# Where block 1's softmax reciprocals are laid out: DMAs through DRAM in place of GpSimd, TensorE and ScalarE

## The chip, the cores and the metric

The kernel runs on the 8 cores of one Trainium2 chip. The batch of 32 sequences is split, 4 to a core; each core has all the weights, and the cores exchange nothing. The metric is the device time in microseconds (us) of the slowest core.

## What is computed

Two transformer blocks in a row, in float32, on x of 100 tokens x 256 features per sequence, with a condition vector and a context of 361 tokens x 192 features. Cut to the shape of it:

```python
# block 0 (16 heads of 16), block 1 (16 heads of 64, rotary positions, exact gelu)
h = modulate(ln(x), cond);  x = x + attend(q(h), k(h), v(h)) @ W_o      # self attention, 100 keys
h = modulate(ln(x), cond);  x = x + attend(q(h), k(ctx), v(ctx)) @ W_co # context attention, 361 keys
h = modulate(ln(x), cond);  x = x + gelu(h @ W_1) @ W_2                 # MLP of 1024

def attend(q, k, v):                                                    # per head
    sim = q @ k.T * scale
    return softmax(sim) @ v                                             # softmax over the keys
```

The kernel computes exp(sim - max) with its row sum, multiplies by v first, and scales the result by 1/sum afterwards. The change concerns only how 1/sum is brought to where that scaling reads it.

## The kernel before

**Staging.** The attention of a core is cut into 160 groups, numbered in one list over both blocks (`Schedule.ORDER`). In a context attention a group is one head of one sequence. All engines walk the list in pairs of groups. For a pair TensorE (PE) writes the scores (`scores`, L1488), VectorE (DVE) takes the maxima (`maximum`, L1075), ScalarE (ACT) takes exponentials and their sums (`exponentials`, L1030), PE turns the exponentials round (`transposes`, L1505), DVE or ACT copies them out of PSUM (`copy_turned`, L1083 or L1040; the list `ACT_COPIES` names the pairs that ACT does), and four groups at a time PE multiplies them by the values (`values`, L1554). The groups of context attention in block 1 are 88 to 103 (sequence 0), then 112 to 159 (sequences 1, 2, 3). Each of these sequences has two **parts** of 8 heads; I write part (s, p).

**Dense steps.** All other work (projections, layer norms, rotary turns, MLP) is a set of steps such as `ck/1/2/3`: kind, block, sequence or pair of sequences, piece. `TIMETABLE` gives each a slot, the number of a group. `ENGINES` says which engines a kind runs on (L is PE, A ACT, D DVE, P GpSimd, called POOL in the profile). Each engine issues its share in the order of the slots and in nothing else: every engine is an in-order queue, and an instruction that waits holds all behind it. DVE's and POOL's share of a step that also runs on ACT stands one slot later unless the word ends in `!`.

**Reciprocals.** When the last group of a part is exponentiated, DVE takes 1/sum (`invert`, L1097): a tile `rinv` with queries on the partitions and 8 heads along the row. In a context attention it has 128 rows for 100 queries: rows 0 to 63 hold queries 0 to 63, rows 64 to 127 hold queries 36 to 99. The features, however, lie in PSUM (`features_out`, one bank) with the features of the heads on the partitions and the queries along the row. So 1/sum must be turned round and repeated over each head's 64 feature rows. Before, that takes three engines:

- step `r2` on POOL (L823): copies `rinv` 64 times over into `rinv_wide`, 128x512;
- step `n2` on PE (L1419): four 128x128 transposes of `rinv_wide` into a dense bank of PSUM;
- step `n2` on ACT (L929): copies that bank to the tile `inverse`, 128x400;
- step `n2` on DVE (L1211): features times `inverse`, the result to SBUF, from where `o2` projects it.

`values` of the next part's first four groups waits for that last product, as there is one bank for features. `r1`, `n1` do the same for self attention, and stay.

**SP.** SyncE issues the loads, also in one order with waits: after the context of sequences 0 and 1 it waits for the last MLP product of block 0, then loads a bias, `w1_f1`, `w1_f2`, and the context of sequences 2 and 3 (each when the one before is turned round, step `ct`), then stores the four results.

## Time and profile before

| | us |
|---|---|
| median of 3 runs | 434.48 (433.9 to 448.14) |
| the profiled execution's own time | 437.43 |
| span of its slowest core, which the profile shows | 435.3 |

| engine | busy, us | share of the span |
|---|---|---|
| TensorE matmul (PE) | 405.3 | 93% |
| TensorE weight load (PEld) | 326.1 | 75% |
| VectorE (DVE) | 305.7 | 70% |
| ScalarE (ACT) | 280.1 | 64% |
| GpSimd (POOL) | 200.7 | 46% |

The shares are means over the whole span: the first 60 us belong to loads and block 0's self attention, block 1's first scores come at about 165 us, and its context attention fills most of what follows 190 us. A matmul's end is modelled by the profile, so the distance from one group's start to the next one's start says better what a group costs than its printed duration. The eight cores lie between 432.1 and 435.3 us.

### The profile page before, as it was taken

How to read it: one execution, taken by the hardware profiler on the slowest of the kernel's cores; microseconds unless marked ns; L12 is line 12 of the kernel's file. 1: busy time of each engine (PE TensorE's matmuls, PEld its weight loads, DVE VectorE, ACT ScalarE, POOL GpSimd, SP SyncE). 2: the span in 40 equal slices, each digit the busy share in tenths (PEclk: the TensorE clock that was granted, in tenths of full speed). 3: DMA queues.
4: the chain of work that ended last, by engine and by line, in shares of the span. 5: the costliest groups of instructions: out<-in, count | busy, mean ns of one | idle time of the engine just before them, and what ended most of it. 6: DMA issues, size and time to landing. Idle time of an engine off the chain costs nothing.

```text
span 435.3 us, 11020 instructions; the slowest of 8 cores (432.1 to 435.3 us)
## 1 busy us (share of the span) xinstructions
PE 405.3 (93%) x4021; PEld 326.1 (75%) x4021; DVE 305.7 (70%) x722; ACT 280.1 (64%) x894; POOL 200.7 (46%) x234
## 2 busy tenths in 40 slices
PE   0999999988999989998999999999989999999997
PEld 0677776776878748886788886788878788888786
DVE  4357667658536657789882788788799986868631
ACT  1389877777855448675682844865953689846542
POOL 5003142625305954245844388575459536462210
PEclk9999999999999898999998999999999999999999
DMA  7990039521100300100000610000010000000000
GB/s 202 275 324 9 10 77 350 161 61 50 50 2 0 132 1 3 35 4 2 1 2 2 195 43 2 2 3 2 0 35 3 2 0 2 2 2 0 3 19 20
DMA packets 11064, 22.69 MB, mean 52 GB/s; under 512 B 4016, under 2 KB 7328, under 8 KB 9604
## 3 DMA queue, kind: packets, MB, share of 16 engines
q1 hardware_dynamic: 10448, 21.58, 16.4%
q8 instruction: 33, 0.54, 0.5%
q10 hardware_dynamic: 564, 0.41, 0.4%
q14 instruction: 19, 0.16, 0.1%
HBM read 21.58 MB, written 0.41 MB: 51 GB/s over the span
## 4 chain that ended last, share of the span: by engine, by line
PE 69%; DVE 17%; ACT 6%; issue 5%; DMA 2%; POOL 1%; SPq 0%; DVEq 0%; ACTq 0%; POOLq 0%
PE dense L1285 43%; PE attention L1488 11%; PE features_out L1554 5%; DVE arena L1075 5%; DVE arena L1083 4%; PE attention L1505 4%; ACT arena L1030 3%; DVE arena L1153 3%; DMA arena<-in_wada 2%; PE dense L1419 1%; PE dense L1361 1%; PE attention L1500 1%; PE dense L1292 1%; DVE arena L1155 1%; DVE kc L1232 1%
## 5 line engine op out<-in xcount | busy, mean ns | idle before, releaser
L1285 PE MATMUL dense<-arena 128*128 128x200 f32 (+7 forms) x832 | 189.1, 378 | 3.0 <-ACT arena L893 1.4
L1285 PEld LDWEIGHTS dense<-arena 128*128 128x128 f32 (+4 forms) x832 | 137.2, 184 | 32.9 <-issue 8.1
L1030 ACT ACTIVATE arena<-attention,arena 128x361 f32<-128x361 f32 (+1 forms) x256 | 113.0, 458 | 43.0 <-DVE arena L1075 42.6
L1075 DVE TENSOR_REDUCE arena<-attention 128x1 f32<-128x361 f32 (+1 forms) x160 | 78.8, 534 | 35.2 <-PE attention L1488 34.6
L806 POOL TENSOR_TENSOR arena<-arena 128x361 f32<-128x361 f32 (+1 forms) x56 | 60.6, 1082 | 56.4 <-DVE arena L1155 54.3
L807 POOL TENSOR_TENSOR arena<-arena 128x361 f32<-128x361 f32 (+1 forms) x56 | 60.4, 1078 | 4.4
L1488 PE MATMUL attention<-kc,q_split 64*128 64x362 f32 x384 | 49.2, 360 | 8.4 <-DVE arena L1083 5.7
L1030 ACT ACTIVATION_READ_ACCUMULATOR arena<-attention,arena 128x1 f32 (+1 forms) x256 | 53.2, 208 | 0.0
L1153 DVE TENSOR_TENSOR arena<-arena 128x361 f32<-128x361 f32 (+1 forms) x56 | 41.3, 738 | 14.5 <-ACT arena L869 11.1
L794 POOL TENSOR_TENSOR arena<-arena 100x1 f32<-100x1 f32 (+1 forms) x28 | 18.3, 654 | 70.3 <-DVE arena L1107 69.9
L1488 PEld LDWEIGHTS attention<-kc,q_split 64*128 64x128 f32 x384 | 29.9, 185 | 23.2 <-DVE arena L1083 11.5
L823 POOL COPY arena<-arena 100x512 f32<-100x512 f32 (+3 forms) x24 | 14.8, 616 | 68.7 <-DVE arena L1097 38.0
L1083 DVE COPY arena<-attention 128x600 f32<-128x600 f32 (+2 forms) x70 | 45.3, 666 | 1.3 <-PE attention L1505 1.2
L1554 PE MATMUL features_out<-arena 128*64 128x100 f32 (+5 forms) x1024 | 43.8, 256 | 0.2 <-issue 0.2
L869 ACT ACTIVATE arena<-dense 128x361 f32<-128x361 f32 (+1 forms) x56 | 27.2, 492 | 25.3 <-PE dense L1285 19.1
L1554 PEld LDWEIGHTS features_out<-arena 128*64 128x64 f32 (+5 forms) x1024 | 33.8, 124 | 11.6 <-issue 7.6
L1505 PEld LDWEIGHTS attention<-arena 64*128 64x128 f32 (+1 forms) x768 | 37.7, 156 | 3.7 <-ACT arena L1030 2.2
L1505 PE MATMUL attention<-arena 64*128 64x64 f32 (+1 forms) x768 | 38.4, 232 | 1.0 <-ACT arena L1030 0.8
L1219 DVE TENSOR_TENSOR arena<-dense,arena 100x256 f32<-100x256 f32 x40 | 16.8, 420 | 31.6 <-PE dense L1285 31.2
L1285 PE MATMUL dense<-ctx_split,ck_split 128*128 128x362 f32 x160 | 35.0, 350 | 0.0
L1285 PE MATMUL dense<-cv_split,ctx_split 128*128 128x512 f32 (+1 forms) x120 | 33.2, 410 | 0.6 <-ACT arena L869 0.6
L1155 DVE STREAM_SHUFFLE arena<-arena 128x361 f32<-128x361 f32 (+1 forms) x56 | 32.6, 581 | 0.0
(84 smaller groups left out, 465.0 us busy)
## 6 DMA issues: line engine op xcount, KB each, us to landing
arena<-in_w_f SPq DMA_DIRECT2D x4, 1024.0 KB, 13.0
arena<-in_ctxT SPq DMA_DIRECT2D x4, 270.8 KB, 8.1
arena<-in_wmod SPq DMA_DIRECT2D x1, 1024.0 KB, 10.5
arena<-in_wada SPq DMA_DIRECT2D x1, 1024.0 KB, 13.8
arena<-in_w_q SPq DMA_DIRECT2D x1, 1024.0 KB, 9.8
arena<-in_w_k SPq DMA_DIRECT2D x1, 1024.0 KB, 11.8
arena<-in_w_v SPq DMA_DIRECT2D x1, 1024.0 KB, 14.3
arena<-in_w_o SPq DMA_DIRECT2D x1, 1024.0 KB, 17.3
```

The costliest lines, as they stand in the source:

```text
L806: then_wait(nc.gpsimd.tensor_tensor(runs, runs, repeat(cos[:, 0:n], shape), ALU.mult))
L807: nc.gpsimd.tensor_tensor(dst, dst, swapped[:, ri % ROPE_SLOTS, 0:reps * n], ALU.add).then_inc(pool_done, 1)
L869: return nc.scalar.activation(dst, dense_bank(step)[:, 0:reps * n], ACT.Copy, scale=SCALE[1] if kind in ("q", "q2") else 1.0)
L1030: ins = nc.scalar.activation(prob[0:rows_, n % PROBS, k * keys:(k + 1) * keys], score_of(n)[0:rows_, k * keys:(k + 1) * keys], ACT.Exp, bi ...
L1075: nc.vector.tensor_reduce(negmax[0:rows_, n % ATTENTION_BANKS, 0:heads], score_of(n)[0:rows_, 0:heads * keys].rearrange("p (h k) -> p h k" ...
L1083: ins = nc.vector.tensor_copy(dst, src)
L1153: then_wait(nc.vector.tensor_tensor(sw.rearrange("p (r n) -> p r n", n=n), dst.rearrange("p (r n) -> p r n", n=n), repeat(sin[:, 0:n], [P, ...
L1155: return nc.vector.stream_shuffle(sw, sw, SWAP)
L1285: mm = nc.tensor.matmul(out_, stationary, moving, start=(n == 0), stop=(n == len(pairs) - 1))
L1488: mm = nc.tensor.matmul(acc, query, key, start=start, stop=stop)
L1505: mm = nc.tensor.transpose(turned_rows(n, t, half)[0:mn], prob[rows_, n % PROBS, m0:m0 + mn], ident[rows_, rows_])
L1554: mm = nc.tensor.matmul(acc, vals, probs, start=start, stop=stop)
```

## The change

For seven of the eight parts of block 1's context attention, all but (3, 1), the reciprocals take another way. `r2` is gone for them, and `n2` runs on DVE alone. SP does it: it waits for `rinv`, writes its 100 distinct queries x 8 heads into a DRAM tensor laid out head by head (two DMAs, of 64 and 36 rows), waits until both have landed, waits until `inverse` is free, and reads back two DMAs, each with the rows of four heads repeated over 64 partitions. DVE's product waits for these instead of for ACT. The reciprocal two parts later, which reuses the slot of `rinv`, waits for the writes instead of for POOL. The seven calls stand in SP's order between the loads of the contexts. Besides, `TIMETABLE` is written anew, and `ACT_COPIES` has 31 pairs instead of 26.

```diff
+SUM_SLOTS, INVERSE_SLOTS, INVERSE_PIECES = 2, 2, 2
+def spread_by_dma(step):
+    return step[:2] == ("n2", 1) and step[2:] != (SEQS - 1, PARTS[1] - 1)
+
 def engines_of(step):
+    if spread_by_dma(step):
+        return "D"
     return ENGINES.get(step[0]) or ENGINES[step[0], step[1]]
...
-   95: ks/1/0/4! cst/1/1/0 bias/0/3/2 ks/1/0/5 r2/1/0/0 q2/1/a/3 ck/1/0/6 t/0/b/2
+   95: nm/0/3/2 ks/1/0/4! ks/1/0/5 q2/1/a/3 ck/1/0/6! t/0/b/2
...
-  153: cv/1/3/5 n2/1/3/0
+  156: cv/1/3/4 n2/1/3/0 cv/1/3/5 st/1/2/2
...
-    20 24 30 34 38 46 52 72 74 76 86 88 90 92 94 96 112 114 116 122 128 132 140 142 150 156
+    14 20 24 28 30 34 38 44 52 60 72 74 76 82 86 88 90 92 96 100 114 122 124 126 128 130 132 138 142 150 154
...
+        inverse_rows = nc.dram_tensor("inverse_rows", [SEQS * PARTS[1], PART_HEADS[1], N], F32, kind="Internal").ap()
...
+                def spread_inverse(s, p):
+                    part = plan.part_at[1, "cross", s, p]
+                    k = through_dram.index(part)
+                    sp.wait_ge(rinv_ready, part + 1)
+                    for first, rows_ in ((0, slice(0, ROWTILE)), (ROWTILE, slice(P + ROWTILE - N, P))):
+                        by_query = inverse_rows[k, :, first:first + rows_.stop - rows_.start].rearrange("h q -> q h")
+                        sp.dma_start(by_query, rinv[rows_, part % SUM_SLOTS, 0:PART_HEADS[1]], allow_slow_non_contiguous=True).then_inc(inverse_stored, 16)
+                    sp.wait_ge(inverse_stored, INVERSE_PIECES * 16 * (k + 1))
+                    sp.wait_ge(dve_done, DVES[normalised(part - INVERSE_SLOTS)])
+                    for j in range(ROWTILES):
+                        row = inverse_rows[k, j]
+                        dst = inverse[row_tile(j), part % INVERSE_SLOTS].rearrange("p (c q) -> p c q", q=N)
+                        src = bass.AP(row.tensor, row.offset, [[0, ROWTILE], [ROWTILES * N, PART_HEADS[1] // ROWTILES], [1, N]])
+                        sp.dma_start(dst, src).then_inc(inverse_loaded, 16)
...
                 load_context1(1)
+                spread_inverse(0, 0)
...
                 load_context1(2)
+                spread_inverse(0, 1)
+                spread_inverse(1, 0)
                 load_context1(3)
+                for s, p in ((1, 1), (2, 0), (2, 1), (3, 0)):
+                    spread_inverse(s, p)
...
-                        if part:
-                            pool.wait_ge(dense_ready, LIN[normalised(part - 1)])
+                        before = [q for q in range(part) if q not in through_dram]
+                        if before:
+                            pool.wait_ge(dense_ready, LIN[normalised(before[-1])])
...
-                        dve.wait_ge(pool_done, POOLS[spread_out(part - SUM_SLOTS)])
+                        wait_spread(dve, part - SUM_SLOTS)
...
-                        dve.wait_ge(act_done, ACTS[step])
+                        if part in through_dram:
+                            dve.wait_ge(inverse_loaded, ROWTILES * 16 * (through_dram.index(part) + 1))
+                        else:
+                            dve.wait_ge(act_done, ACTS[step])
```

**DVE, from the reciprocal of part (1, 1) to its product** (L1075 and L1116 are the maxima, L1083 the copy of turned exponentials, L1211 and L1255 the product with the reciprocals; other lines are rotary turns, splits of queries and keys, layer norms). The twelve rows that end with the product, before; the reciprocal (L1097) stands three rows above them:

```order
L1155 STREAM_SHUFFLE arena<-arena 128x400 [waits dve_step]
L1224 TENSOR_TENSOR q_split<-arena,q_split 128x256 [waits act_done]
L1232 TENSOR_TENSOR kc_49<-arena,kc_49 128x361 [waits act_done]
L1102 BN_STATS arena<-arena 100x6 [waits dve_done]
L1105 BN_AGGR arena<-arena 100x2 [waits dve_step]
L1107 TENSOR_SCALAR arena<-arena 100x1 [waits dve_step]
L1075 TENSOR_REDUCE arena<-attention 128x1 [waits sc_ready] x2
L1153 TENSOR_TENSOR arena<-arena 128x361 [waits act_done,pool_done]
L1155 STREAM_SHUFFLE arena<-arena 128x361 [waits dve_step]
L1153 TENSOR_TENSOR arena<-arena 128x361 [waits act_done,pool_done]
L1155 STREAM_SHUFFLE arena<-arena 128x361 [waits dve_step]
L1211 TENSOR_TENSOR arena<-features_out,arena 128x4x100 [waits act_done,part_ready]
```

The twelve rows that end with the same product in the change; the reciprocal (L1138) stands two rows above them:

```order
L1194 TENSOR_TENSOR arena<-arena 128x400 [waits act_done,pool_done]
L1196 STREAM_SHUFFLE arena<-arena 128x400 [waits dve_step]
L1268 TENSOR_TENSOR q_split<-arena,q_split 128x256 [waits act_done]
L1194 TENSOR_TENSOR arena<-arena 128x361 [waits act_done,pool_done]
L1196 STREAM_SHUFFLE arena<-arena 128x361 [waits dve_step]
L1276 TENSOR_TENSOR kc_49<-arena,kc_49 128x361 [waits act_done]
L1116 TENSOR_REDUCE arena<-attention 128x1 [waits sc_ready] x2
L1194 TENSOR_TENSOR arena<-arena 128x361 [waits act_done,pool_done]
L1196 STREAM_SHUFFLE arena<-arena 128x361 [waits dve_step]
L1194 TENSOR_TENSOR arena<-arena 128x400 [waits act_done,pool_done]
L1196 STREAM_SHUFFLE arena<-arena 128x400 [waits dve_step]
L1255 TENSOR_TENSOR arena<-features_out,arena 128x4x100 [waits inverse_loaded,part_ready]
```

One pair of maxima lies between reciprocal and product in both; a rotary turn has come in, a layer norm's three small rows and the copy of turned exponentials (now ACT's for this pair) have gone out.

**PE, around the step `n2` of part (3, 0)** (L1488 and L1532 are scores, L1505 and L1549 the turning of exponentials, L1554 and L1598 the products with the values). Before:

```order
L1285 MATMUL dense<-cv_split,ctx_split 105x512 x5
L1419 MATMUL dense<-arena 128x128 x4
L1488 MATMUL attention<-kc_49,q_split 128x362 x6
L1505 MATMUL attention<-arena 128x64 x4
L1505 MATMUL attention<-arena 105x64 x2
L1505 MATMUL attention<-arena 128x64 x4
L1505 MATMUL attention<-arena 105x64 x2
L1554 MATMUL features_out<-arena 64x100 x12
```

The change, from the dense step ahead of the scores of the same pair of groups:

```order
L1329 MATMUL dense<-arena 100x256 x4
L1532 MATMUL attention<-kc_49,q_split 128x362 x6
L1549 MATMUL attention<-arena 128x64 x4
L1549 MATMUL attention<-arena 105x64 x2
L1549 MATMUL attention<-arena 128x64 x4
L1549 MATMUL attention<-arena 105x64 x2
L1598 MATMUL features_out<-arena 64x100 x12
```

The four transposes of 128x128 are gone; in the whole program seven such rows of four go, and nothing of another shape is added to PE.

**SP, around the load of the last context.** The change:

```order
L755 DMA inverse_rows<-arena 64x8x1 [waits rinv_ready]
L755 DMA inverse_rows<-arena 36x8x1
L763 DMA arena<-inverse_rows 64x4x100 [waits dve_done,inverse_stored]
L763 DMA arena<-inverse_rows 64x4x100
L706 DMA arena<-in_ctx 128x2x192 [waits dense_ready]
L706 DMA arena<-in_ctx 105x192
L706 DMA arena<-in_ctx 128x2x64
L706 DMA arena<-in_ctx 105x64
```

The four loads of the last context stood directly behind those of the context before; now the four DMAs of part (1, 0), shown, and ahead of them those of part (0, 1) stand between.

## Rows read from the trace of the kernel before

**Rows 1.** The page: the span, and busy time, share and instructions of each engine.

```profile
span 435.3 us, 11020 instructions; the slowest of 8 cores (432.1 to 435.3 us)
PE 405.3 (93%) x4021; PEld 326.1 (75%) x4021; DVE 305.7 (70%) x722; ACT 280.1 (64%) x894; POOL 200.7 (46%) x234
```

**Rows 2.** Windows: stretch, its length; per engine busy us (instructions); clock, DMA share, GB/s.

```profile
245.00:300.00 55.00, 54.59 (x506) 43.61 (x504) 46.69 (x105) 36.09 (x126) 37.60 (x38) 0.97 0.12 40
300.00:345.00 45.00, 43.10 (x398) 36.43 (x398) 41.09 (x94) 27.55 (x74) 27.73 (x28) 0.98 0.04 10
345.00:390.00 45.00, 44.63 (x386) 37.73 (x382) 34.04 (x78) 34.41 (x82) 26.36 (x28) 0.98 0.01 2
390.00:435.00 45.00, 41.94 (x407) 35.08 (x405) 22.56 (x53) 21.93 (x64) 7.88 (x11) 1.00 0.04 10
sum 435.00, PE 405.26 PEld 326.09 DVE 305.67 ACT 280.06 POOL 200.66; mean PE 45.03 PEld 36.23 DVE 33.96 ACT 31.12 POOL 22.30
```

**Rows 3.** Waits of PE: who waited for whom, us in total, times, longest.

```profile
PE dense L1292 <- DMA arena<-in_wada: 9.7, 1, 9.7
PE attention L1488 <- DVE arena L1083: 7.2, 11, 1.5
```

**Rows 4.** The page: the chain that ended last, by engine.

```profile
PE 69%; DVE 17%; ACT 6%; issue 5%; DMA 2%; POOL 1%; SPq 0%; DVEq 0%; ACTq 0%; POOLq 0%
```

**Rows 5.** Timeline of PE at two of the seven steps: start, length, instruction.

```profile
322.71 0.60 PE L1419 MATMUL dense<-arena 128*128 128x128 f32 x4
323.14 1.52 PE L1285 MATMUL dense<-arena 128*128 128x200 f32 x8
...
386.00 0.70 PE L1419 MATMUL dense<-arena 128*128 128x128 f32 x4
386.53 2.27 PE L1285 MATMUL dense<-arena 128*100 128x256 f32 x8
```

**Rows 6.** Single lines: instruction, count, duration in ns min/median/max; last row: the page's.

```profile
L823 POOL COPY arena<-arena x12: 611/613/1354, 226.6 to 413.1; 128x512 f32<-128x512 f32 x8, 100x512 f32<-100x512 f32 x4
...
L1083 DVE COPY arena<-attention x70: 439/728/783, 28.7 to 414.2; 128x600 f32<-128x600 f32 x38, 100x512 f32<-100x512 f32 x16, 100x288 f32<-100x288 f32 x16
...
L1040 ACT COPY arena<-attention x26: 637/662/675, 69.4 to 410.6; 128x600 f32<-128x600 f32 x26
...
L1075 DVE TENSOR_REDUCE arena<-attention 128x1 f32<-128x361 f32 (+1 forms) x160 | 78.8, 534 | 35.2 <-PE attention L1488 34.6
```

**Rows 7.** Timeline: POOL's copy for (1, 0); DVE's reciprocals and products of (1, 1), (3, 0).

```profile
314.29 0.61 POOL L823 COPY arena<-arena 128x512 f32<-128x512 f32 x1 [5.14 <-issue]
...
338.51 0.19 DVE L1097 RECIPROCAL arena<-arena 128x8 f32<-128x8 f32 x1
...
345.69 0.56 DVE L1211 TENSOR_TENSOR arena<-features_out,arena 128x400 f32<-128x400 f32 x1
...
400.57 0.19 DVE L1097 RECIPROCAL arena<-arena 128x8 f32<-128x8 f32 x1
...
406.23 0.57 DVE L1211 TENSOR_TENSOR arena<-features_out,arena 128x400 f32<-128x400 f32 x1
```

**Rows 8.** DMA issues of small loads (count, KB each, us from issue to landing).

```profile
arena<-in_cols SPq DMA_DIRECT2D x2, 0.8 KB, 2.0
...
arena<-in_ctx SPq DMA_DIRECT2D x4, 64.0 KB, 2.3
```

**Rows 9.** SP's issues of one context, and the DMA traffic of 254 to 258 us.

```profile
255.02 1.89 SPq L687 DMA_DIRECT2D arena<-in_ctx  x4
...
DMA packets 778, 0.37 MB, mean 92 GB/s; under 512 B 417, under 2 KB 778, under 8 KB 778
...
q1 hardware_dynamic: 778, 0.37, 34.5%
```

**Rows 10.** The page, SP's queue over the span: packets, MB, share of 16 engines.

```profile
q1 hardware_dynamic: 10448, 21.58, 16.4%
```

More of the change, by code:

```diff
@@ L75 @@
 TURNED_PROBS = 6
-SUM_SLOTS, INVERSE_SLOTS = 2, 2
+SUM_SLOTS, INVERSE_SLOTS, INVERSE_PIECES = 2, 2, 2
 TURN, VALUES, OUT = 2, 4, 5
@@ L609, in spread_out, with wait_spread @@
             return "r1" if kind == "self" else "r2", L, s, p
+        through_dram = [part for part in range(len(plan.parts)) if spread_by_dma(normalised(part))]
+        def wait_spread(engine, part):
+            if part in through_dram:
+                engine.wait_ge(inverse_stored, INVERSE_PIECES * 16 * (through_dram.index(part) + 1))
+            else:
+                engine.wait_ge(pool_done, POOLS[spread_out(part)])
         def features_done(engine, kind, L, s, p):
```

239 lines of the change are left out of this document (121 added, 118 removed).

## The prediction

> **What bounds the kernel.** I read the busy shares first, then the stretches, then the waits and the chain. By the shares PE is busy 93% of 435.3 us and no other engine over 70% [rows 1]. The stretches say where that holds. From 245 to 435 us, where most of block 1's context attention runs, PE is busy 54.59 + 43.10 + 44.63 + 41.94 = 184.3 of 190 us, so it idles 5.7 us there, the last store included [rows 2]. Only between 300 and 345 us has it a rival, DVE with 41.09 of 45 us. The whole span has 435 - 405.26 = 29.7 us of idle PE, so 24.0 us lie ahead of 245 us, and 9.7 of those are one wait for the first weights [rows 2, 3]. The chain of waits gives PE 69%, DVE 17% and ACT 6% [rows 4]: where it leaves PE it goes over maximum, exponential and copy of one pair of groups, while PE fills the time with dense work. So time is won in block 1 by taking work off PE, and in block 0 only by better order.
>
> **What goes, on PE.** Seven times four transposes of 128x128. Four of them print 0.60 or 0.70 us, but the next group starts 0.43 or 0.53 us after they start [rows 5]; the others of the seven lie between. 7 x 0.48 = 3.3 us. PE has hardly any idle time there, so I count all of it: **-3.3 us**. By the printed durations it would be 7 x 0.65 = 4.6, my other end; below, 0, if what follows on PE waits for another engine instead.
>
> **What goes, elsewhere.** Seven copies on POOL of 0.61 us [rows 6] and seven on ACT. POOL's were also gates: for part (1, 0) POOL stood 5.1 us in front of its copy until the reciprocal came, with rotary turns queued behind [rows 7]. Neither engine sets the end: POOL is busy 46%, ACT 64% [rows 1]. Cost of all this: 0; the cover is PE's own work, and a gain could come only where DVE waits for a rotary turn.
>
> **Copies of turned exponentials.** `ACT_COPIES` grows by five, so DVE loses 5 x 0.73 = 3.6 us and ACT gains 5 x 0.66 = 3.3 us, about what its dropped copies leave free [rows 6]. Three of the moved pairs are 124, 126 and 130, in DVE's fullest stretch [rows 2]. PE waited 7.2 us in all for DVE's copies at the scores [rows 3], most of it in block 0. I take **-1.0 us**, between 0 and 3.6.
>
> **The other moves of the timetable.** Most steps move by one to three slots; each still issues the same instructions on the same engines. They can win at most part of the 24.0 - 9.7 = 14.3 us that PE idles ahead of 245 us apart from the first weights, and what they lose is not bounded by a row. I take 0, between -6 (under half of that idle time) and +6.
>
> **What is added: the way through DRAM.** Per part SP issues two writes, waits, and issues two reads. The trace of before shows no write of 4-byte pieces, so I bound it. An issue takes 1.89 / 4 = 0.47 us [rows 9]. A load of 0.8 KB in small pieces lands 2.0 us after its issue, 64 KB in 256 pieces of 256 B after 2.3 us [rows 8]. The reads are 256 pieces of 400 B each, near the latter. The writes are 512 + 288 = 800 pieces of 4 B. In a short burst of small pieces 778 packets took 34.5% of 16 x 4 us, that is 28 ns each [rows 9]; 800 spread over 16 engines are then 50 x 28 ns = 1.4 us more. So: 0.5 + 2.0 + 1.4 to the landing of the second write, 0.5 + 2.3 for the second read, **6.7 us** from reciprocal to data. Lower end, without the 1.4: 5.3 us. Upper end: a packet costs the mean of all on that queue, 16.4% of 16 x 435.3 us over 10448, 109 ns [rows 10]; then 50 x 109 ns = 5.5 us for the writes, 32 x 109 ns = 3.5 us for the reads, and 0.5 + 2.0 + 5.5 + 0.5 + 2.3 + 3.5 = 14.3 us. I take 6.7, as the burst of [rows 9] is on an otherwise idle queue, as here.
>
> The Trainium skill, "DMA: Bandwidth & Descriptors", Rules for kernel authors, speaks against such a write: a strided last dimension becomes one descriptor per element, and one should rearrange so that it is contiguous. The same page (Anatomy of one DMA) puts the fixed cost of a DMA at about 2.0 us, most of it the receipt of the last write, and heaviest for HBM; by that a round trip has 4.0 us of fixed cost where my loads' rows give 4.3, and the sum would not change.
>
> **Is it hidden?** The product on DVE is where it could show. Before, the distance from reciprocal to product is 7.2 us for (1, 1) and 5.7 us for (3, 0) [rows 7], and by the same two kinds of row 9.1 to 40.4 us for the other five. In the change the product of (3, 0) stands one pair of groups later, so behind two more maxima and a copy, 2 x 0.53 + 0.73 = 1.8 us [rows 6]: 7.5 us. For (1, 1) a turn replaces a layer norm and a copy, in the order above, and I leave 7.2. So at 6.7 us the data are there every time, with half a microsecond to spare at the tightest. Cost: 0; if a part is late, DVE stands at the product with maxima and copies of the next pair queued behind it, then PE at its next scores, and at the values of the next part.
>
> **SP's order.** The last context's loads now stand behind part (1, 0). SP reaches them at about 314.0 + 0.9 (two write issues) + 3.5 + 0.9 (two read issues) = 319.3, plus 1.9 + 2.3 to land: 323.5 us. Before, DVE began that context's layer norm at about 322.6 us; in the change that stands behind the product of (1, 0), at about 325 us. Hidden. The loads of the MLP weights stand behind part (0, 0), whose reciprocal comes 13 us ahead of their own wait. Cost: 0. The reciprocals that reuse `rinv` wait only for writes two parts back: 0.
>
> **Sum.** -3.3 - 1.0 = -4.3 us on the profiled execution, 437.4 to 433.1 us. That execution is 2.9 us above the median of the runs shown, 434.5; on the median: **430.2 us**.
>
> **Rivals.**
> - *PE's work was not the limit* (no gain). For it: 31% of the chain is not PE [rows 4], and PEld is busy only 75% [rows 1]; the removed steps left gaps that a wait for DVE fills. Against it: PE idles 5.7 of 190 us. Together with a timetable that costs a little: 434 to 442 us. The Trainium skill, "Perfetto Trace Analysis", Identifying the Most-Contended Engine, says matmul busy time is no good measure and weight-load busy time is one; by that PE has a quarter of its time free, and this rival is the forecast.
> - *The new order wins in block 0 too.* For it: 14.3 us of idle PE and three more of the copies there on ACT. Winning 6 of them gives 424 us. Against it: nothing in the change touches block 0 otherwise.
> - *The round trip is late* (slower). The place is DVE's product in five or six parts, the price for a round trip R is the sum of R minus the gaps: at 10 us 2.8 for (1, 1), 2.5 for (3, 0), and 0.8 + 0.9 for two of the others, 7 us, already more than the 4.3 won. At 12 us it is 4.8 + 4.5 + 2.8 + 2.9 + 0.8 = 16 us, so 446. Slower by over 2% (443.2) asks for 13 us of waits, R of about 11.4. At the upper end, 14.3 us, the same sum is 7.1 + 6.8 + 5.1 + 5.2 + 3.1 + 0.4 = 28 us, so 458. For it: pieces of 4 B, 109 ns per mean packet [rows 10]. Against it: that mean is made of pieces of some 2 KB (21.58 MB over 10448). The page on DMA (Specifications), in the Trainium skill, has transfers under 512 B done as read-modify-write, which would speak for this rival.
>
> **Chances.** Forecast (427 to 434) 0.44; no gain (434 to 443) 0.31; block 0 wins (under 427) 0.17, and 0.12 of it under 425.8; late round trip, over 443.2, 0.08. The range takes the first two and parts of the others: 424 to 441 us. A difference under 2% of this kernel (8.7 us) is what a measurement can hardly tell from none: faster 0.12, same 0.80, slower 0.08.
>
> **What would show it.** PE's busy time falls by 3 to 5 us with 28 fewer matmuls. The two writes land under 4.5 us after the first issue, the reads 2.3 us after theirs; DVE's products show no idle time that ends with a DMA. PE's idle time after 245 us stays near 6 us. Wrong would be: waits of DVE for `inverse_rows` of a microsecond or more; PE's idle time grown by what the transposes took; or windows ahead of 245 us that move by more than 6 us.

## The result, and the profile after

The changed kernel takes **518.8 us** (median of 4 runs, 516.6 to 519.7). The kernel before, run beside it four times, takes 441.1 us by its median and 433.9 at best; the ratio is **1.194**, interval 1.188 to 1.201. Ratios, here and below, leave out slow runs: those in which one die shows a lower granted clock and a longer time, or which take over 1.5% more than the fastest of their kernel (two of these four of before; two of four of e3, one of two of e15). The forecast was 430.2 us with a range up to 441.

The profiled execution spans 517.6 us against 435.3. Its busy section (1), the queue of the two new transfers (3) and the chain by engine (4):

```profile
PE 429.5 (83%) x3993; PEld 343.9 (66%) x3993; DVE 302.4 (58%) x716; ACT 283.9 (55%) x895; POOL 194.0 (37%) x227
...
q1 hardware_dynamic: 20052, 23.04, 16.1%
...
PE 57%; DMA 15%; DVE 11%; issue 9%; ACT 3%; SPq 2%; POOL 1%; another core or an unknown queue 1%; DVEq 0%; POOLq 0%; ACTq 0%
```

The 28 transposes are gone (x3993 for x4021, [rows 1]). ScalarE (ACT) alone has one instruction more: six copies of turned exponentials (one pair of groups takes two) and two loads of its function tables, of 1.28 us each, have come in, seven copies have gone. PE's busy time grew because part of its matmuls ran at a lower granted clock (0.89 on this core, 0.98 before). The queue has 9604 packets more [rows 10]. In the chain of waits PE fell from 69% to 57%, and DMA rose from 2% to 15% [rows 4]. The stretches say when (columns as in [rows 2]):

```profile
245.00:300.00 55.00, 47.65 (x402) 38.35 (x402) 34.62 (x82) 30.09 (x99) 28.40 (x28) 0.84 0.19 55
300.00:345.00 45.00, 39.32 (x354) 32.46 (x354) 32.15 (x76) 24.62 (x76) 18.46 (x18) 0.93 0.02 1
345.00:390.00 45.00, 25.04 (x190) 20.13 (x189) 23.66 (x56) 14.72 (x39) 18.97 (x18) 0.77 0.14 19
390.00:435.00 45.00, 39.20 (x300) 32.51 (x298) 24.51 (x58) 30.88 (x69) 14.56 (x17) 0.86 0.04 6
435.00:480.00 45.00, 32.07 (x250) 26.09 (x249) 19.12 (x41) 12.96 (x37) 10.49 (x11) 0.71 0.07 6
```

Between 245 and 435 us PE idles 38.8 us where it idled 5.7 before [rows 2], and does far fewer matmuls in each stretch: 190 in the third, with 386 before.

SyncE's own timeline over the middle of block 1 shows the round trips: first the two writes of a part, then, once both have landed, its two reads (start us, us that the issues took).

```profile
326.67 1.22 SPq L755 DMA_DIRECT2D inverse_rows<-arena  x2
346.07 1.57 SPq L763 DMA_DIRECT2D arena<-inverse_rows  x2
347.69 2.22 SPq L706 DMA_DIRECT2D arena<-in_ctx  x4
364.14 1.23 SPq L755 DMA_DIRECT2D inverse_rows<-arena  x2
382.50 1.24 SPq L763 DMA_DIRECT2D arena<-inverse_rows  x2
...
399.66 1.22 SPq L755 DMA_DIRECT2D inverse_rows<-arena  x2
418.88 1.23 SPq L763 DMA_DIRECT2D arena<-inverse_rows  x2
433.52 1.23 SPq L755 DMA_DIRECT2D inverse_rows<-arena  x2
451.98 1.24 SPq L763 DMA_DIRECT2D arena<-inverse_rows  x2
```

From the first write's issue to the reads' issue it is 19.4, 18.4, 19.2, 18.5 us (18.2 in the mean of all seven, 14.7 to 19.4), where I had 3.9; these four are parts (1, 0), (1, 1), (2, 0) and (2, 1). The reads then land 2.9 to 5.1 us after their issue. The last context's loads, queued behind part (1, 0) on SyncE, leave at 347.7 us. The waits of the whole execution (engine, place, what was waited for, us in all, times, longest) name two kinds of loss:

```profile
DVE arena L1255 <- DMA arena<-inverse_rows: 49.0, 6, 13.2
...
ACT arena L1036 <- remote: 26.7, 3, 10.8
...
DVE arena L1116 <- remote: 21.6, 3, 8.2
...
PE attention L1549 <- issue: 7.1, 1, 7.1
```

The first is VectorE at the product, six times of seven. The others are the second kind: "issue" is an engine that waits for nothing the profile shows, and "remote" is a release that the profile cannot trace. The kernel before has no wait named remote at all, and none of PE named issue that is longer than 0.9 us after 200 us. The full timeline around the writes of 364 us shows what those are:

```profile
373.43 0.53 PEld L1549 LDWEIGHTS attention<-arena 64*128 64x128 f32 x10
373.60 0.51 PE L1549 MATMUL attention<-arena 64*128 64x64 f32 x10
...
380.35 0.25 PEld L1549 LDWEIGHTS attention<-arena 64*105 64x105 f32 x1 [6.38 <-issue]
381.16 0.44 PE L1549 MATMUL attention<-arena 64*105 64x64 f32 x2 [7.06 <-issue]
...
381.37 0.59 ACT L1036 COPY arena<-dense 128x512 f32<-128x512 f32 x1 [8.95 <-remote]
...
386.95 0.57 DVE L1255 TENSOR_TENSOR arena<-features_out,arena 128x400 f32<-128x400 f32 x1 [13.23 <-DMA arena<-inverse_rows]
...
387.67 3.71 PE L1329 MATMUL dense<-arena 128*100 128x256 f32 x8 [6.06 <-DVE arena L1255]
```

TensorE stops at 374.1 us inside a group of 12 matmuls, after the tenth, with nothing to wait for that the profile shows, and goes on at 381.2. ScalarE resumes at the same moment, 1.1 us ahead of the reads' issue at 382.5. Then comes the first kind: VectorE has waited 13.2 us for the factors and TensorE 6.1 us for its product. The eight matmuls after it take 3.71 us, where the kernel before has 1.9 to 2.3 us for eight of that shape: the granted clock is 0.50 from 387.6 to 391.4 us too, its lower level, 1.2 GHz. Between 376 and 381 us no engine does any work to speak of (VectorE waits for the factors anyway), and the granted clock is 0.50:

```profile
376.00:381.00 5.00, 0.00 (x0) 0.25 (x1) 0.00 (x0) 0.00 (x0) 0.09 (x1) 0.50 0.00 0
```

No packet of a DMA starts there (last two columns, share and GB/s). So the time of a write isn't time of the DMA engines. The DMA view of 364 to 383 us, then of 374 to 376 us (queue, packets, MB, share of 16 engines), and that of the kernel before from 364 to 383 us:

```profile
q14 instruction: 2, 0.02, 3.8%
q1 hardware_dynamic: 828, 0.00, 2.1%
...
q14 instruction: 1, 0.01, 25.9%
...
q8 instruction: 1, 0.02, 0.4%
q14 instruction: 1, 0.01, 0.2%
```

All the pieces of both writes take 2.1% of 16 x 19 us, 6.4 us in sum, 0.4 us per engine. In the same 19 us two packets that bring instructions take 3.8%, 11.6 us; in the kernel before, two such packets in the stretch of the same times take 0.6%, 1.8 us. One of the two starts between 374 and 376 us, as TensorE stops, and takes 25.9% of 16 x 2 us, 8.3 us, so that it was under way through the whole stop and ended after TensorE had gone on (the view puts a packet's whole time where it starts, which is why the row of 376 to 381 us shows none). A packet of the same queue and size took 0.2% of 16 x 19 us, 0.6 us, before.

### The profile page after: what moved, and what is told of

Same layout as the page of the kernel before. It is cut to its first block, busy times and chain, and to the rows that moved or that the text cites. A ratio compares the mean times of both kernels' runs of the same rounds, so it can differ in the third digit from the quotient of the medians.

```text
span 517.6 us, 10966 instructions; the slowest of 8 cores (505.3 to 517.6 us)
## 1 busy us (share of the span) xinstructions
PE 429.5 (83%) x3993; PEld 343.9 (66%) x3993; DVE 302.4 (58%) x716; ACT 283.9 (55%) x895; POOL 194.0 (37%) x227
## 4 chain that ended last, share of the span: by engine, by line
PE 57%; DMA 15%; DVE 11%; issue 9%; ACT 3%; SPq 2%; POOL 1%; another core or an unknown queue 1%; DVEq 0%; POOLq 0%; ACTq 0%
PE dense L1329 35%; DMA inverse_rows<-arena 11%; PE attention L1532 9%; PE features_out L1598 5%; DVE arena L1116 4%; PE attention L1549 3%; DVE arena L1124 2%; DMA arena<-inverse_rows 2%; DMA arena<-in_wada 1%; ACT arena L1071 1%; PE attention L1544 1%; PE dense L1463 1%; PE dense L1405 1%; DVE arena L1194 1%
## 5 line engine op out<-in xcount | busy, mean ns | idle before, releaser
L1329 PE MATMUL dense<-arena 128*128 128x200 f32 (+6 forms) x832 | 200.1, 394 | 16.7 <-DVE arena L1255 13.7
L1329 PEld LDWEIGHTS dense<-arena 128*128 128x128 f32 (+4 forms) x832 | 145.4, 195 | 49.6 <-issue 20.5
L1116 DVE TENSOR_REDUCE arena<-attention 128x1 f32<-128x361 f32 (+1 forms) x160 | 78.9, 534 | 53.8 <-PE attention L1532 31.5
L1532 PE MATMUL attention<-kc,q_split 64*128 64x362 f32 x384 | 52.0, 375 | 19.5 <-issue 8.3
L834 POOL TENSOR_TENSOR arena<-arena 100x1 f32<-100x1 f32 (+1 forms) x28 | 17.7, 632 | 114.6 <-DVE arena L1148 113.4
L1532 PEld LDWEIGHTS attention<-kc,q_split 64*128 64x128 f32 x384 | 31.7, 195 | 34.3 <-issue 16.2
L1598 PE MATMUL features_out<-arena 128*64 128x100 f32 (+5 forms) x1024 | 46.5, 264 | 9.0 <-DVE arena L1255 8.8
L1598 PEld LDWEIGHTS features_out<-arena 128*64 128x64 f32 (+5 forms) x1024 | 36.3, 130 | 21.1 <-DVE arena L1255 10.1
L1549 PE MATMUL attention<-arena 64*128 64x64 f32 (+1 forms) x768 | 41.1, 241 | 8.6 <-issue 7.1
L1549 PEld LDWEIGHTS attention<-arena 64*128 64x128 f32 (+1 forms) x768 | 40.1, 164 | 12.0 <-issue 7.0
L1255 DVE TENSOR_TENSOR arena<-features_out,arena 128x400 f32<-128x400 f32 (+1 forms) x24 | 12.0, 501 | 57.1 <-DMA arena<-inverse_rows 49.0
L1329 PE MATMUL dense<-ctx_split,ck_split 128*128 128x362 f32 x160 | 38.4, 374 | 7.8 <-issue 3.9
L1124 DVE COPY arena<-attention 128x600 f32<-128x600 f32 (+2 forms) x64 | 41.2, 663 | 2.9 <-PE attention L1549 2.4
L1081 ACT COPY arena<-attention 128x600 f32<-128x600 f32 (+2 forms) x32 | 20.7, 652 | 34.0 <-PE attention L1549 19.3
L1329 PEld LDWEIGHTS dense<-ctx_split,ck_split 128*128 128x128 f32 x160 | 29.6, 209 | 12.0 <-DVE arena L1263 5.2
```

The costliest lines, as they stand in the source:

```text
L1081: ins = nc.scalar.copy(dst, src)
L1116: nc.vector.tensor_reduce(negmax[0:rows_, n % ATTENTION_BANKS, 0:heads], score_of(n)[0:rows_, 0:heads * keys].rearrange("p (h k) -> p h k" ...
L1124: ins = nc.vector.tensor_copy(dst, src)
L1329: mm = nc.tensor.matmul(out_, stationary, moving, start=(n == 0), stop=(n == len(pairs) - 1))
L1532: mm = nc.tensor.matmul(acc, query, key, start=start, stop=stop)
L1549: mm = nc.tensor.transpose(turned_rows(n, t, half)[0:mn], prob[rows_, n % PROBS, m0:m0 + mn], ident[rows_, rows_])
```

## The experiments

Two theories at first: A, the delay grows with the number of pieces; B, any write to DRAM behind a reciprocal is slow. Theory E is for the second kind of loss: the engines run out of instructions while the writes are out.

**e1, rows instead of pieces.** Same bytes, 100 pieces of 32.

```diff
-  by_query = inverse_rows[k, :, first:...].rearrange("h q -> q h")
+  by_query = inverse_rows[k].rearrange("h q -> (h q)")[first * 8:...].rearrange("(q h) -> q h", h=8)
```

> The change with one edit: each write to DRAM lays a query's 8 reciprocals side by side (100 pieces of 32 B in place of 800 of 4 B). The bytes, the two write DMAs, the waits and the two reads stay; the reciprocals come to other heads and queries than they should, which no duration depends on. Theory A (the count of 4-byte pieces sets how long a write takes to land; 17.7 to 18.8 us in the change): SP waits 2 to 4 us for the writes, reciprocal to data is 8 to 10 us, and the kernel takes 428 to 445 us. Theory B (any write to DRAM that is waited for takes some 18 us here): still 18 us per part and about 518 us.

Measured: 436.8 us, ratio 1.006 (1.004 to 1.008). SyncE's timeline for part (1, 1):

```profile
338.96 1.08 SPq L756 DMA_DIRECT2D inverse_rows<-arena  x2
341.63 1.25 SPq L764 DMA_DIRECT2D arena<-inverse_rows  x2
```

2.7 us from write to read here, 2.2 us in the mean of all seven (2.0 to 2.7), no wait at a product for the factors, none named remote. The 82 us between this kernel and the changed one hang on the form of the writes alone. B falls.

**e2, half the pieces.** Only heads 0 to 3 are written (400 pieces); all chunks of a read come from one row.

```diff
-  ... inverse_rows[k, :, ...]   rinv[rows_, part % SUM_SLOTS, 0:PART_HEADS[1]]
+  ... inverse_rows[k, 0:4, ...] rinv[rows_, part % SUM_SLOTS, 0:4]
-  src = [[0, ROWTILE], [ROWTILES * N, PART_HEADS[1] // ROWTILES], [1, N]]
+  src = [[0, ROWTILE], [0, PART_HEADS[1] // ROWTILES], [1, N]]
```

> The change with the reciprocals of only four of the eight heads written, in pieces of 4 B (400 pieces in two DMAs), and all four chunks of a read taken from the same written rows; so the data are wrong for most heads, the reads move as many bytes and pieces as before. Theory A (time to land goes with the count of pieces): SP waits 8 to 10 us for the writes in place of 18, and the kernel takes 445 to 475 us. Theory B (fixed time): 18 us and about 518 us. Theory C (size of the piece decides, whatever the count): 18 us and about 518 us too, but then e1 is fast.

Measured: 565.8 us (one run), outside everything expected. The writes land as late as with 800 pieces, 17.7 us in the mean (16.2 to 19.2), so A falls:

```profile
337.47 1.24 SPq L755 DMA_DIRECT2D inverse_rows<-arena  x2
354.00 1.57 SPq L764 DMA_DIRECT2D arena<-inverse_rows  x2
```

The time is longer still because the reads now ask 256 times for one row of 400 bytes instead of 64 times for each of four, and land after 8.4 to 14.8 us instead of 2.9 to 5.1. That was my edit's side effect, and it hinted at the cause: accesses that meet at one address.

**e3, the writes with nobody waiting.** The kernel before, whole, plus the 4-byte writes, which SyncE alone awaits.

```diff
+  sp.wait_ge(rinv_ready, part + 1)
+  (the two 4-byte writes of the change)
+  sp.wait_ge(inverse_stored, 2 * 16 * (k + 1))
```

> The kernel before, complete and with its own timetable, in which SP also writes the reciprocals of the seven parts to DRAM in pieces of 4 B; nobody reads them, and only SP waits until they have landed (and the reciprocal two parts later). Theory D (a slow write costs only those who wait for it): within 1% of before, 431 to 440 us. Theory E (while the pieces land, the loading of instructions on the same DMA engines stands still too, and engines run out of instructions): TensorE shows gaps of 4 to 7 us that end with issue while a write is out, 15 to 40 us in all, and the kernel takes 448 to 475 us.

Measured: 462.4 us by the median of four runs, ratio 1.057 (1.047 to 1.067). The waits it has and the kernel before has not:

```profile
DVE arena L1090 <- remote: 10.4, 1, 10.4
...
PE attention L1518 <- issue: 6.1, 4, 3.1
...
DVE arena L1229 <- remote: 5.5, 1, 5.5
PE features_out L1572 <- issue: 4.2, 3, 2.6
```

Nobody needs the data and still the engines stand still; it costs 0.057 x 434 = 24.7 us (20 to 29 by the interval). It isn't SyncE's changed order: e6, below, has the same order and loses nothing. E holds in its effect. That instruction packets are held up the DMA view above shows, one of them for the whole length of a stand-still; that this is what stops the engines is my reading, and what holds the packets up no run shows. A slow one by itself is not enough: in e13, below, one takes 6.2% of 16 x 4 us, 4.0 us, and TensorE goes on meanwhile.

**e4, the new order without the new way.** The changed timetable and `ACT_COPIES`, but every part goes over GpSimd, TensorE and ScalarE as before.

> The change's timetable and its list of copies with the old way of the reciprocals in all eight parts: GpSimd's copy (its seven steps put back in slots 95, 104, 119, 127, 138, 146 and 152), TensorE's transposes and ScalarE's copy. No DMA through DRAM. If the new order by itself is neutral: 430 to 441 us. If the order is part of the loss: over 443 us. The loss of the change is then to 518 us what the way through DRAM costs.

Measured: 442.5 us, ratio 1.0185 (1.0155 to 1.0214), between the two ranges expected: 8 us over before, and e1 is 5.4 us faster than it. The 8 us are not the order's alone. VectorE's product stands where the change has it, TensorE's and ScalarE's share of the step in the same slot, and at six products VectorE waits 8.7 us in all for ScalarE's copy, 2.3 us before:

```profile
DVE arena L1250 <- ACT arena L965: 8.7, 6, 2.1
```

**e5, e15, e16: how many pieces share an address range.** The changed kernel with 4-byte pieces in slots of 64, 8 and 32 bytes of their own, everything else on the write side unchanged (theory F).

```diff
-  inverse_rows = nc.dram_tensor(..., [SEQS * PARTS[1], PART_HEADS[1], N], ...)
+  inverse_rows = nc.dram_tensor(..., [SEQS * PARTS[1], PART_HEADS[1], N, 16], ...)   # 2 in e15, 8 in e16
-  by_query = inverse_rows[k, :, first:...]
+  by_query = inverse_rows[k, :, first:..., 0]
-  row = inverse_rows[k, j]
+  row = a["w1_q"]
```

> The changed kernel, but each 4-byte piece is written into a slot of 64 bytes of its own in DRAM (100 x 8 slots), and the reads take rows of a weight of the same shape instead (so the factors are not the reciprocals; what is written is used by nobody, but SyncE waits for it as before). Number of pieces, their size and the engines' work stay. Theory C (a 4-byte piece to DRAM is what is slow, wherever it goes): writes still take 16 to 19 us from issue to SyncE's resumption, other engines run out of instructions meanwhile, and the time stays at about 519 us (510 to 530). Theory F (what is slow is that 8 to 16 pieces, moved by different DMA engines, fall into the same 64 bytes): writes land in 2 to 4 us, no stand-still, and the time is that of the rows of 32 bytes, about 437 us (434 to 442).

> As e5 (each 4-byte piece in a slot of its own, reads from a weight, so the factors are not the reciprocals), but the slots are 8 bytes long instead of 64. So 8 pieces share 64 bytes where in the changed kernel 16 do, and the 800 pieces span 6.4 KB instead of 3.2. Theory F1 (pieces that share a line are done one after another, each some 1.1 us: 16 x 1.1 = 18 us): about half the landing of the changed kernel's writes, 8 to 11 us from issue to SyncE's resumption, and a time of 445 to 475 us. Theory F2 (any sharing brings the whole delay, or it is a matter of a small region of DRAM): 16 to 19 us as in the changed kernel, and about 510 to 525 us.

> As e5 with slots of 32 bytes, so two pieces share 64 bytes and none share 32. In e1 two rows of 32 bytes share 64 bytes, and landed in about 2.2 us. Theory F1: 2 pieces in line, 3 to 4.5 us to SyncE's resumption, 436 to 440 us. If 64 bytes is the unit and any sharing brings the whole delay (F2): 16 to 19 us and 510 to 525 us.

Write and read issues of part (1, 1), of e5, then e15, then e16:

```profile
334.66 1.29 SPq L755 DMA_DIRECT2D inverse_rows<-arena  x2
337.96 1.25 SPq L763 DMA_DIRECT2D arena<-in_w_q  x2
```

```profile
341.18 1.29 SPq L755 DMA_DIRECT2D inverse_rows<-arena  x2
349.71 1.25 SPq L763 DMA_DIRECT2D arena<-in_w_q  x2
```

```profile
336.70 1.29 SPq L755 DMA_DIRECT2D inverse_rows<-arena  x2
341.45 1.25 SPq L763 DMA_DIRECT2D arena<-in_w_q  x2
```

| kernel | 4-byte pieces per 64 bytes | write to read issue, mean of 7 (range) | time |
|---|---|---|---|
| e5 | 1 | 3.1 us (2.6 to 3.3) | 436.8, ratio 1.008 |
| e16 | 2 | 4.6 us (4.3 to 5.2) | 436.7, ratio 1.009 |
| e15 | 8 | 7.8 us (6.1 to 9.3) | 448.6 (one run) |
| the change | 16 | 18.2 us (14.7 to 19.4) | 518.8, ratio 1.194 |

Same 800 pieces, same size, and the delay falls as they lie further apart. So theory C of e2 (the size of the piece decides) falls as well, and F holds in the main. It is not in proportion (8 gave 7.8 us, just under my 8 to 11; 2 gave 4.6, just over my 3 to 4.5). That 64 bytes is the unit no run shows: the slots thin the pieces out in every larger stretch by the same factor, and only a unit of 32 bytes or less is spoken against, by e16, where each has a stretch of 32 bytes to itself and the write still takes 1.5 us longer than in e5. In e15, with VectorE waiting 9.9 us for factors in four places, no wait named remote is left. The slots also stretch each part's rows from 3.2 to 6.4, 25.6 and 51.2 KB; e1 wrote into 3.2 KB at full speed, so a small region alone isn't slow, but how memory serves such pieces no run shows.

With the pieces apart the instruction packets are quick too: in 334 to 352 us of e5 three of them take 0.6% of 16 x 18 us, 1.7 us.

**e6, as many small writes inside SBUF.** As e3, with a spare SBUF tensor as the destination. It is not the same layout: each piece stays on its own partition, 8 bytes from the next, so no pieces of different partitions lie side by side.

```diff
-  sp.dma_start(inverse_rows[k, :, first:...].rearrange("h q -> q h"), rinv[rows_, ...])
+  sp.dma_start(spare_rows[rows_, :, 0], rinv[rows_, ...])
```

> The kernel before, complete, plus the seven pairs of writes of 512 + 288 pieces of 4 bytes that nobody reads, into a spare SBUF tensor in the place of DRAM (the same kernel with DRAM took 462.4 us, 1.057 of the kernel before). Theory C' (the size of the piece alone is slow, whatever memory it goes to): 16 to 19 us from issue to landing here too, engines out of instructions, about 455 to 465 us. Theory D' (it is DRAM, or the way there, that is slow for pieces of 4 bytes): landing in 2 to 4 us, no wait named issue or remote beyond those of the kernel before, and 434 to 438 us.

Measured: 433.3 us, ratio 1.0007 (0.998 to 1.003), a little under its range. C' falls. D' is left by this run, but e5 narrows it: in DRAM too pieces of 4 bytes are harmless when they lie apart. Whether SBUF would bear pieces of different partitions side by side is not shown.

**e12 and e13, fast rows made late.** e1, with six and with three transfers (hops) of 64 bytes within DRAM between the landing of the rows and the reads. They are not free of shared lines, as I had meant them to be: the trace has 32 packets of 4 bytes for a hop. The 64 bytes of data are 16 of them, all into the same 64 bytes; the others count up the semaphore.

```diff
+  for hop in range(HOPS):
+      sp.dma_start(spare_row, inverse_rows[k, 0, 0:16]).then_inc(hopped, 16)
+      sp.wait_ge(hopped, 16 * (HOPS * k + hop + 1))
```

> The kernel of e1 (changed timetable, rows of 32 bytes, 436.8 us), but between the landing of the writes and the reads SyncE sends six transfers of 64 bytes within DRAM one after the other and waits for each, about 2 to 2.6 us each: the round trip becomes 19 to 22 us, about as late as in the changed kernel, without pieces that share a line. Theory L (lateness is most of the loss): by the sum of round trip less room for six parts (9.3 to 12.9 us in e1) it costs 50 to 70 us, so 485 to 505 us, with no waits named issue or remote beyond those of e1. Theory E (the stand-still of all engines is most of it): under 465 us. The difference to the 519 us of the changed kernel is what the stand-still costs on top.

> As e12 but three transfers within DRAM instead of six. In e12 one took about 4.6 us, not 2.6, so the round trip was 34 to 36 us and the waits of VectorE at the product came to 152 us for a time 154 us above e1; the sum of round trip less room over six parts says the same (155). With three hops the round trip is about 20.5 us, that of the changed kernel without its stand-still, and the sum is 10.2 + 9.8 + 10.8 + 7.6 + 10.6 + 11.2 = 60 us. Main theory (lateness costs microsecond for microsecond): 490 to 503 us, waits for the factors of 55 to 65 us. Then the changed kernel's 519 us hold some 20 us or more beyond lateness, which is what the stand-still of the engines adds (e3 measured 25 us by itself). Rival: the loss in e12 grows faster than the waits (the clock in idle stretches), and three hops give 505 to 520 us, which would leave the stand-still no share of its own.

Measured: 591.1 us (1.363) and 507.5 us (1.170). A hop took 4.6 us in e12, not the 2 to 2.6 I had put down, so e12 missed its range and e13 was added. The wait at the product, of e12 and of e13:

```profile
DVE arena L1262 <- DMA arena<-inverse_rows: 152.1, 7, 26.4
```

```profile
DVE arena L1262 <- DMA arena<-inverse_rows: 65.1, 6, 14.5
```

Over e1 they lose 154.3 and 70.7 us, so a microsecond of VectorE's wait at the product costs 1.0 to 1.1 us of the kernel. Neither has a wait named remote; e12 has one stop of TensorE named issue, of 7.5 us, and e13 none over those of e1, so the price is that of lateness, with little else in it. e13 is above its 490 to 503 and inside the range of its rival, which had the loss grow faster than the waits. That mechanism did not show: the longer waits of e12 cost less per microsecond (1.01) than those of e13 (1.09). e13 came out high because a hop there took 4.1 to 5.7 us and round trips came to up to 24.3 us, not 20.5. The changed kernel waits 49.0 us there, worth 49 to 53; 29 to 33 of its 82 us are left. The stand-still, 20 to 29 us by e3, explains most or all of that; up to 13 us are not assigned, and the split supposes that it costs as much in the new order as in the old.

**e7 and e8, the new way in the old order.** Timetable and `ACT_COPIES` of before without the removed steps; e7 with the rows of e1, e8 with true rows: VectorE turns the tile, and four plain DMAs write rows.

```diff
   nc.vector.reciprocal(rinv_square[:, 0:heads], sums[...])
+  nc.vector.transpose(rinv_turned[:], rinv_square[:])
...
+  for row, column, first in ((0, 0, 0), (32, 0, 32), (64, 28, 64), (96, 0, 68)):
+      sp.dma_start(inverse_rows[k, :, first:first + 32 - column], rinv_turned[row:row + 8, column:32])
```

> The layout by DMAs as in the change, with rows of 32 bytes instead of pieces of 4 (the values land in a wrong order), but the timetable and the copies of ScalarE of the kernel before (less the removed steps). The kernel of e1 (1.006 of before) had the new timetable, and the new timetable alone costs 1.0185. If the two add up, this one takes 1.006 - 1.0185 + 1 = 0.988 of before: about 429 us, which is the -4.3 us of the prediction's sum (TensorE -3.3, copies -1.0) with a round trip of about 6.5 us hidden in the gaps of 7.2 us and more. Rival: the old timetable leaves parts (1,1) and (3,0) too little room for the round trip, waits for the factors appear there, and the time is 433 to 438 us.

> A complete version with right values: timetable and copies of the kernel before, and behind each reciprocal VectorE turns the 128 x 32 tile in 32 x 32 blocks, so that four plain DMAs (8 partitions x 128 bytes, one of them 8 x 16 bytes) write rows to DRAM, and the two reads stay as in the change. Beside e7 it has one short instruction of VectorE more per part (7 x 0.1 to 0.3 us) and two more issues of SyncE (about 1.2 us more of round trip: 8 to 9 us from the reciprocal to the data, over the gaps of 7.2 and 7.5 us by 1 to 2 us each, hidden elsewhere). Main theory: 1 to 4 us over e7, 0.990 to 0.998 of the kernel before (430 to 434 us), no engine out of instructions. Theory C/E (any write to DRAM behind a reciprocal, with its wait, stalls the engines): over 450 us.

Measured: 443.1 us, ratio 1.024 (1.021 to 1.027), and 444.4 us, 1.028 (1.025 to 1.030). Both are outside everything expected, the rival's 433 to 438 us included. At the reciprocal of part (2, 1) e7 is 3.5 us ahead of before (378.65 against 382.12 us). That isn't the gain that I had counted: 3.1 us of it are there at the reciprocal of part (0, 0) (223.13 against 226.26), ahead of which the two kernels are the same. At the product of (0, 1) VectorE waits 3.2 us for the factors. Then, VectorE and TensorE of e7:

```profile
399.80 0.19 DVE L1138 RECIPROCAL arena<-arena 128x8 f32<-128x8 f32 x1
...
406.69 0.57 DVE L1255 TENSOR_TENSOR arena<-features_out,arena 128x400 f32<-128x400 f32 x1 [3.98 <-DMA arena<-inverse_rows]
```

```profile
408.89 1.27 PE L1532 MATMUL attention<-kc,q_split 64*128 64x362 f32 x6 [3.93 <-DVE arena L1124]
...
410.87 3.73 PE L1329 MATMUL dense<-arena 128*100 128x256 f32 x8
```

6.9 us of round trip meet a room that was 5.7 us before [rows 7] and is 2.9 us here (6.9 less the wait), as VectorE gets there sooner. VectorE waits 4.0 us with a copy of turned probabilities (L1124) queued behind, TensorE 3.9 us for that copy, and then the granted clock is 0.50 to 0.53 until 414.7 us: eight matmuls take 3.73 us. A third product, of (2, 1), waits 2.2 us for TensorE's values; I read this as a slot that was right while there were transposes before it.

**e9, e10, e14: mending that.** As e8; e9 moves the products of (0, 1), (2, 1) and (3, 0) one slot later, e10 only that of (3, 0), by two; e14 moves the first two and sends (3, 0) the old way.

> The complete version of e8 (old timetable, VectorE turns the tile, 1.0277 of before) with three of the seven products moved one slot later in VectorE's order: (0,1) from 107 to 108, (2,1) from 145 to 146, (3,0) from 153 to 154, the places where the trace shows VectorE waiting at the product (for the reads, or for TensorE's values) with a copy of turned probabilities behind it and TensorE behind that copy. Main theory: the loss of e7 and e8 is that cork: those waits go or shrink to under 1 us, and the time comes to the kernel before less most of the 4.3 us, 429 to 434 us (0.990 to 1.001). Rival: the single bank for the values makes the next part's values wait instead, and the loss stays, 440 to 446 us.

> As e8, but only the product of (3,0) moved, by two slots, from 153 to 155. Main theory: about two thirds of the loss of e8 over its sum sits at that one product (3.98 us of wait at VectorE in e7, a stop of 3.93 us of TensorE, then matmuls at half the clock for a while, 5 us in all), so 435 to 440 us, between e8 and e9. Rival: nothing gained, 443 to 446 us.

> Complete, right values: as e9 (1.0031 of before, old timetable, VectorE turns the tile), but the part (3,0) also goes the old way through GpSimd, TensorE and ScalarE, with its product back in slot 153, so that only six parts go by DMA. In e9 the one wait for the reads left was at that part (2.67 us at VectorE, 2.14 us of TensorE, then four groups at half the clock, about 1.5 us more). Main theory: 3 to 5 us less than e9, 0.992 to 0.996 of before, 430.5 to 432.5 us. Rival: the remaining difference comes from elsewhere (the products that wait for TensorE's values), and the time stays at 434 to 437 us.

Measured: e9 435.6 us, 1.003 (1.0005 to 1.0056), a little over its range; e10 440.5 us, 1.015 (1.013 to 1.018), half a microsecond over its; e14 433.6 us, 0.9985 (0.996 to 1.001), above its. e14 lies between its main theory and its rival. Moving three products by one slot is worth 10.7 us (e9 against e8); it brings the new way level with the old and not ahead of it.

**e11, the change with turned rows.** The changed timetable and the rows of e8.

> The changed kernel complete with right values, its own timetable, but the tile turned on VectorE and rows of 128 bytes written in the place of the 4-byte pieces. Landing as in e8 (about 2 us from the write to SyncE's resumption). Theory F: as e1 plus a short instruction of VectorE per part: 1.006 to 1.012 of before, 436 to 440 us. It would show that the whole loss of the changed kernel beyond its timetable comes from the form of the writes. Rival: VectorE's extra work and SyncE's extra issues cost more than 3 us, over 441 us.

Measured: 435.3 us, 1.003 (1.000 to 1.005), a little under its range. The change as it was meant, with another form of write, costs next to nothing and gives nothing. No version here beats the kernel before by more than the measurement is uncertain.

## Why the prediction was wrong, point by point

- **The step that failed: the landing of the writes.** I had 0.5 + 2.0 + 1.4 = 3.9 us, and as upper end 8.0 us within a round trip of 14.3; it was 18.2 us, and 20.1 to 24.2 us from reciprocal to product in six parts (33.7 in the first, which has room for it). My bounds priced the pieces as time of the DMA engines, by packets [rows 9, 10]. Of that time there was less than I had counted, 0.4 us per engine in place of 1.4. The delay lies behind it, between the last packet and the semaphore, where no row of before could show it, since it has no write of such pieces. An upper end taken from packet time did not bound it, and I should have said so.
- **The Trainium skill's rule, set aside.** "DMA: Bandwidth & Descriptors" (Rules for kernel authors) says to rearrange so that the last dimension is contiguous. By e1, which does just that, the trace agrees: 2.2 us against 18.2. The fixed cost of about 2.0 us (Anatomy of one DMA), which the page gives for transfers issued from GpSimd, fits e1's rows, issued from SyncE, as well, and not the changed kernel's.
- **The rival "the round trip is late" was the case.** With the measured round trips and the rooms I listed, its sum is (23.0 - 7.2) + (23.7 - 7.5) + (20.1 - 9.2) + (22.8 - 9.1) + (24.2 - 11.2) + (23.1 - 13.9) = 79 us, so 509. Its price of one microsecond for each of wait holds (1.0 to 1.1, e12 and e13). That 509 comes near the measured 519 is in part chance: VectorE waited only 49 us, not 79, as the stand-still made its rooms longer, and the stand-still took the rest. I gave it 0.08 because its R stopped at 14.3. The rule I cited for it (the Trainium skill, "DMA: Bandwidth & Descriptors", Specifications) speaks of transfers under 512 bytes as read-modify-write; e1 (32 bytes) and e5 (4 bytes apart) are under 512 too and are fast, so by the runs the size alone does not decide.
- **Not foreseen: the stand-still of the engines.** 24.7 us by e3, with the clock at 0.50 in the gap shown above. No rival had it.
- **"Cost 0" for the order of SyncE.** The last context's loads left at 347.7 us instead of about 320, as everything on SyncE was late, but VectorE waited for them 0.6 us in all. The reason given failed, the cost was near 0 all the same.
- **The term of -4.3 us** (transposes -3.3, copies -1.0). e1's TensorE is 3.9 us less busy than before, with 28 fewer matmuls. In the new order the way by DMA is worth 5.4 us with e1's rows and 6.9 us with turned ones (e4 against e1 and e11), but that is measured against VectorE's waits for ScalarE in e4, so the term has the right sign and its size is not shown. In the old order it is worth 0.7 us at best (e14, six parts, within the noise), and costs 10 us where the products stay in their slots (e7).
- **The term 0 for the timetable** was too low: +8 us by e4, beyond my end of +6, though e4's waits for ScalarE are in it. Part of it is surely the order's: ahead of the reciprocal of part (0, 0), where nothing but the order and the list of copies differs, the ten traces with the new order need 226.5 to 232.9 us (mean 228.6), the eight with the old one 222.8 to 227.4 (mean 225.3), so some 3 us. Which of its moves does it stays open. The two terms are not independent: the new order suits steps that are no longer there, the old one those that were.
- **The rival "no gain"** (434 to 442 us) has, within half a microsecond, the time of every version whose writes land fast and whose products have room: e1, e5, e9, e11, e14 and e16 take 433.6 to 436.8 us. Its condition, a timetable that costs a little, was met; that gaps take back what the transposes leave is shown at single products (e7), not for the whole kernel.
- **Hidden or not.** With fast rows (e1) the judgement "hidden" held, with 9.3 us of room at the tightest part for about 6.5. In the old order at (0, 1) and (3, 0) it did not.

## What to carry to other kernels

Before a tile is written to DRAM, look at which separately described pieces come to lie side by side: 16 pieces of 4 bytes in every 64 bytes landed in 18.2 us, one in 3.1. Transpose on an engine first and write rows, since a scattered write can be nearly free for the DMA engines and still land several times later. Bound an unknown transfer by its landing, not by its packets, and if no row has such a write, keep the upper end open. And a step that is taken out or hidden does not free time by itself: the waits that a product's slot was placed for move with it, and here e7 lost 10 us that came back only when three products had moved (e9).

## Hardware behaviour that was not expected

- Two writes of 512 + 288 pieces of 4 bytes to DRAM: 0.4 us per DMA engine, 18.2 us to the semaphore; 7.8, 4.6 and 3.1 us with 8, 2 and 1 pieces per 64 bytes; 2.2 us as rows of 32 bytes. As many pieces inside SBUF, each on its own partition, cost the kernel nothing (e6).
- While such writes are out, engines can stop with nothing to wait for that the profile shows, whether or not anyone needs the data: TensorE once for 7.1 us in the middle of a group; the longest waits named remote are 10.8 us of ScalarE and 10.4 us of VectorE (e3). An instruction packet that starts with a stop took 8.3 us instead of 0.6.
- 256 reads of one row of 400 bytes land in 8.4 us and more (e2), 64 reads of each of four such rows in 2.9 us and more.
- A transfer of 64 bytes within DRAM, waited for, goes as 16 pieces of 4 bytes (32 packets with those of the semaphore) and takes 4.1 to 5.7 us, where the rows from SBUF to DRAM of e1 took 2.0 to 2.7.
- After stops of TensorE of 3.9 us (e7) and 6.1 us (the change) the next eight matmuls of 128x256 take 3.7 us instead of 1.9 to 2.3, at a granted clock of 0.50 to 0.53.
